# Mixture-of-experts blocks of falling width, taken in an order found on chip

## What was changed

Experts 0 and 1 keep blocks of 320 slots at the start. The other 14 are sorted on chip by their row counts, largest first, and take blocks of 320, 320, 312, 304, 296, 288, 280, 272, 264 and then five times 256 slots. The matmuls, evictions, splits, row loads and scatters go over a block's own width; a block of 256 has two pieces of rows instead of three. Rows over an expert's width go to the overflow loop, whose table now counts with each expert's own width. The order is made on VectorE right after the routing, and SyncE and ScalarE read each block's expert from it. The loops over the blocks are unrolled.

```diff
+    FIXED = 2
+    SORTED = E - FIXED
+    LEAST, STEP = 2 * P, 8
+    widths = [B] * FIXED + [max(LEAST, min(B, B + STEP - STEP * s)) for s in range(SORTED)]
-    EXTRAS = N * TOPK // B
+    EXTRAS = N * TOPK // (LEAST + 1)
...
+    def expert_of_block(eng, s):
+        if s < FIXED:
+            return s
+        return eng.value_load(turn_i[0:1, s - FIXED:s - FIXED + 1], min_val=FIXED, max_val=E - 1)
...
+        def order_experts():                      # vector, ahead of block 0
+            dve.wait_ge(order_consts, 2)
+            square = [1, SORTED, SORTED]
+            do(nc.vector.scalar_tensor_tensor(out=key[:, :], in0=ahead[0:1, FIXED:E], scalar=float(E), in1=key_off[:, :],
+                                              op0=ALU.mult, op1=ALU.add))
+            do(tt(larger[:, :, :], key[:, :].unsqueeze(1).to_broadcast(square), key[:, :].unsqueeze(2).to_broadcast(square), ALU.is_gt))
+            do(red(out=place[:, :], in_=larger[:, :, :], axis=AX.X, op=ALU.add))
+            do(tt(chosen[:, :, :], place[:, :].unsqueeze(1).to_broadcast(square), turn[:, :].unsqueeze(2).to_broadcast(square),
+                  ALU.is_equal))
+            do(tt(chosen[:, :, :], chosen[:, :, :], number[:, :].unsqueeze(1).to_broadcast(square), ALU.mult))
+            do(red(out=turn_fp[:, :], in_=chosen[:, :, :], axis=AX.X, op=ALU.add))
+            nc.vector.tensor_copy(turn_i[:, :], turn_fp[:, :]).then_inc(turns_ready, 1)
...
         def find_extras():
             dve.wait_ge(const_ready, 1)
+            do(tt(chosen[:, :, :], place[:, :].unsqueeze(2).to_broadcast([1, SORTED, SORTED]),
+                  turn[:, :].unsqueeze(1).to_broadcast([1, SORTED, SORTED]), ALU.is_equal))
+            do(tt(chosen[:, :, :], chosen[:, :, :], room_of[:, :].unsqueeze(1).to_broadcast([1, SORTED, SORTED]), ALU.mult))
+            nc.vector.memset(room[:, 0:FIXED], float(B))
+            do(red(out=room[:, FIXED:E], in_=chosen[:, :, :], axis=AX.X, op=ALU.add))
+            nc.vector.memset(room_step[:, E - 1:E], 0.0)
+            do(tt(room_step[:, 0:E - 1], room[:, 1:E], room[:, 0:E - 1], ALU.subtract))
+            do(tt(starts[:, :, :], starts[:, :, :], room[:, :].unsqueeze(2).to_broadcast([1, E, MOST]), ALU.add))
...
+            do(tt(ended_n[:, :, :], ended[:, :, :], room_step[:, :].unsqueeze(1).to_broadcast([1, EXTRAS, E]), ALU.mult))
+            do(red(out=room_fp[:, :], in_=ended_n[:, :, :], axis=AX.X, op=ALU.add))
+            do(tt(room_fp[:, :], room_fp[:, :], room[:, 0:1].to_broadcast([1, EXTRAS]), ALU.add))
...
-            do(ts(before_fp[:, :], before_fp[:, :], float(B), float(B), ALU.mult, ALU.add))
+            do(ts(before_fp[:, :], before_fp[:, :], float(B), None, ALU.mult))
+            do(tt(before_fp[:, :], before_fp[:, :], room_fp[:, :], ALU.add))
...
-                last = nc.tensor.matmul(h_ps[c % 2][:, 0:B], w[:, i, at:at + P], x[:, i, k, :],
+                last = nc.tensor.matmul(h_ps[c % 2][:, 0:columns(s)], w[:, i, at:at + P], x[:, i, k, 0:columns(s)],
...
-        with sp.Fori(0, E // 2 - 1) as j:
-            for i in range(2):
-                ahead_two(2 * j + i, i)
+        for s in range(E - 2):
+            e = expert_of_block(sp, s + 2)
...
+            load_up(sp, e, s % 2)
...
+            load_rows(s + 2, e * region, s % 2)
...
+            load_down(sp, e, s % 2)
```

More of the change, by code:

```diff
@@ L304, in gpsimd @@
                                 pattern=[[1, P]], channel_multiplier=-1).then_inc(consts_ready, 1)
+        experts.order_consts(pool)
         NORM, PICK, SLOT = 12, 2, 8
@@ L854, in vector @@
         experts.split_up_low(dve, 1)
+        dve.wait_ge(last_step, routed(NT - 1, SLOTS))
     def tensor(pe):
@@ L1040, in attention_stage @@
     return Programs(sync, gpsimd, scalar, vector, tensor)
-FirstSteps = namedtuple("FirstSteps", "load_biases load_weights split_up_high split_up_low")
+FirstSteps = namedtuple("FirstSteps", "load_biases load_weights split_up_high split_up_low order_consts")
 def expert_stage(nc, ctx, shared, x1, w1, b1, w2, b2, slots_x, block_rows, region):
@@ L1062, in expert_stage, with width, pieces, pieces_to @@
     WC = W1C + W2C
[L1063 to L1066, removed]
-    EXTRAS = N * TOPK // B
-    PIECES = 2
-    assert B <= BANK and E % 2 == 0 and Q == WHOLE + 1
+    FIXED = 2
+    SORTED = E - FIXED
+    LEAST, STEP = 2 * P, 8
+    widths = [B] * FIXED + [max(LEAST, min(B, B + STEP - STEP * s)) for s in range(SORTED)]
+    Q = -(-B // P)
+    MOST = -(-(N - LEAST) // B)
+    EXTRAS = N * TOPK // (LEAST + 1)
+    PIECES = 2
+    assert B <= BANK and E % 2 == 0 and all(LEAST <= w <= B for w in widths)
+    def width(s):
+        return widths[s] if s < E else B
+    def pieces(s):
+        return [(at, min(P, width(s) - at)) for at in range(0, width(s), P)]
+    def pieces_to(s):
+        return sum(len(pieces(i)) for i in range(s))
+    def puts_to(q, s):
+        return 16 * sum(1 for i in range(s) if q < len(pieces(i)))
+    def loads_to(s):
+        return 16 * sum(1 + (width(i) % P > 0) for i in range(s % 2, s + 1, 2))
     w1_p = w1.rearrange("e (k p) h -> e p k h", p=P)
@@ L1093, in expert_stage @@
     assert end <= PROBS_AT
-    (x_in, yT, xT_hi, xT_lo, hT_hi, hT_lo), end = carve(
+    (x_in, yT, xT_hi, xT_lo, hT_hi, hT_lo, larger, chosen, key, place, turn_fp, room, room_step, room_fp,
+     expert_fp, before_fp, row_fp), end = carve(
         PROBS_AT, ("x_in_sb", P, (2, Q, WIDTH), F32), ("yT_sb", P, (2, DC, B), F32), ("xT_hi", P, (2, DC, B), F32R),
-        ("xT_lo", P, (2, DC, B), F32R), ("hT_hi", P, (2, HC, B), F32R), ("hT_lo", P, (2, HC, B), F32R))
+        ("xT_lo", P, (2, DC, B), F32R), ("hT_hi", P, (2, HC, B), F32R), ("hT_lo", P, (2, HC, B), F32R),
+        ("larger", 1, (SORTED, SORTED), F32), ("chosen", 1, (SORTED, SORTED), F32),
+        ("key", 1, (SORTED,), F32), ("place", 1, (SORTED,), F32), ("turn_fp", 1, (SORTED,), F32), ("room", 1, (E,), F32),
+        ("room_step", 1, (E,), F32), ("room_fp", 1, (EXTRAS,), F32), ("expert_fp", 1, (EXTRAS,), F32),
+        ("before_fp", 1, (EXTRAS,), F32), ("row_fp", 1, (EXTRAS,), F32))
     assert end <= VALUES_AT
@@ L1114, in expert_stage @@
     end_e = sb("end_e", [1, E], F32)
-    expert_fp = sb("expert_fp", [1, EXTRAS], F32)
-    before_fp = sb("before_fp", [1, EXTRAS], F32)
-    row_fp = sb("row_fp", [1, EXTRAS], F32)
     expert_i = sb("expert_i", [1, EXTRAS], I32)
@@ L1121, in expert_stage @@
     extras_i = sb("extras_i", [1, 1], I32)
+    key_off = sb("key_off", [1, SORTED], F32)
+    turn = sb("turn", [1, SORTED], F32)
+    number = sb("number", [1, SORTED], F32)
+    room_of = sb("room_of", [1, SORTED], F32)
+    turn_i = sb("turn_i", [1, SORTED], I32)
     h_ps = [shared.banks[0][:, i * BANK:(i + 1) * BANK] for i in range(2)]
@@ L1127, in expert_stage @@
     const_step, const_ready = sem("const_step"), sem("const_ready")
+    order_step, order_consts, turns_ready = sem("order_step"), sem("order_consts"), sem("turns_ready")
     step, table_ready, pool_waited = sem("step"), sem("table_ready"), sem("pool_waited2")
@@ L1141, in wait @@
             eng.wait_ge(s, value)
[L1143 to L1154, removed]
     def extras(eng, extra):
@@ L1164, in extras @@
                     for q in range(Q):
-                        eng.wait_ge(put[q], 16 * j + 16 * E)
+                        eng.wait_ge(put[q], 16 * j + puts_to(q, E))
+                        eng.sem_inc(extras_passed, 1)
                     extra(j, E + j)
@@ L1171, in expert_of, with order_consts_made @@
         return eng.value_load(expert_i[0:1, bass.ds(j, 1)], min_val=0, max_val=E - 1)
+    def expert_of_block(eng, s):
+        if s < FIXED:
+            return s
+        return eng.value_load(turn_i[0:1, s - FIXED:s - FIXED + 1], min_val=FIXED, max_val=E - 1)
+    def order_consts_made(pool):
+        nc.gpsimd.iota(key_off[:, :], pattern=[[-region, SORTED]], base=-region * FIXED, channel_multiplier=0,
+                       allow_small_or_imprecise_dtypes=True)
+        nc.gpsimd.iota(turn[:, :], pattern=[[1, SORTED]], base=0, channel_multiplier=0, allow_small_or_imprecise_dtypes=True)
+        nc.gpsimd.iota(number[:, :], pattern=[[1, SORTED]], base=FIXED, channel_multiplier=0, allow_small_or_imprecise_dtypes=True)
+        nc.gpsimd.iota(room_of[:, :], pattern=[[-STEP, SORTED]], base=B + STEP, channel_multiplier=0,
+                       allow_small_or_imprecise_dtypes=True).then_inc(order_step, 1)
+        pool.wait_ge(order_step, 1)
+        nc.gpsimd.tensor_scalar(room_of[:, :], room_of[:, :], float(B), float(LEAST), ALU.min, ALU.max).then_inc(order_consts, 1)
+        nc.gpsimd.tensor_scalar(key_off[:, :], key_off[:, :], float(E), float(E - 1 - FIXED), ALU.mult, ALU.add).then_inc(order_step, 1)
+        pool.wait_ge(order_step, 2)
+        nc.gpsimd.tensor_tensor(out=key_off[:, :], in0=key_off[:, :], in1=turn[:, :], op=ALU.subtract).then_inc(order_consts, 1)
     def load_up(sp, e, i):
@@ L1187, in load_biases, with columns @@
```

(190 more changed lines are left out.)

## What the kernel has to compute

```python
x = x + gnn(layernorm(x), x2, v, adj)             # x: 2048 x 256, 8 heads
xf = layernorm(x)
logits = xf @ Wg + bg                             # 16 experts
w, idx = top_k(logits, 2); w = softmax(w)
combine = einsum('tk,tke->te', w, one_hot(idx))
for e in range(16):
    h = gelu(xf @ W1[e] + b1[e])                  # 256 -> 1024
    y = h @ W2[e] + b2[e]                         # 1024 -> 256
    out = out + combine[:, e:e+1] * y
x = x + out
```

## The kernel as it stood

| | |
|---|---|
| time, median of 3 (lowest to highest) | 879.23 us (878.2 to 880.27) |
| profiled execution: time, span | 878.83 us, 876.9 us |
| mean granted TensorE clock | 0.972 |
| busy: PE, PEld, DVE, ACT, POOL | 94%, 82%, 79%, 74%, 34% |
| blocks worked off by the expert stage: scatters (L1291), weight loads | 48 (16 x 3), 32 (16 x 2) |

### Profiler output for the unedited kernel

How to read it: one execution, slowest core, us unless ns; L and a number is a source line. 1 busy time by engine, 2 the same in 40 slices (tenths; PEclk the granted TensorE clock), 3 DMA queues, 4 the chain that set the end, 5 groups by cost and what they waited for, 6 DMA issues and landing times. The chain is left out here.

```text
span 876.9 us, 25016 instructions
## 1 busy us (share of the span) xinstructions
PE 820.5 (94%) x8866; PEld 716.8 (82%) x8866; DVE 695.3 (79%) x1518; ACT 649.6 (74%) x1004; POOL 300.1 (34%) x681
## 2 busy tenths in 40 slices
PE   5799999999999999999999999856999999999992
PEld 4568888888888888888888888745999999999992
DVE  6888888888888888888888988647787887878860
ACT  5599989889989989989989989714566656556630
POOL 6121224434434434434434432330132422423333
PEclk9899999999999999999999999977999999999997
DMA  9911201202201202202202200443457657566312
GB/s 298 273 41 23 44 21 38 56 21 38 56 21 38 56 21 38 57 17 42 56 15 44 55 11 19 155 134 119 145 134 199 165 144 211 141 167 190 84 14 27
DMA packets 55847, 75.12 MB, mean 86 GB/s; under 512 B 5408, under 2 KB 48576, under 8 KB 55744
## 3 DMA queue, kind: packets, MB, share of 16 engines
q1 hardware_dynamic: 46016, 56.90, 20.8%
q0 software_dynamic: 9728, 16.86, 11.8%
HBM read 66.25 MB, written 16.92 MB: 95 GB/s over the span
## 5 line engine op out<-in xcount | busy, mean ns | idle before, releaser
L905 PE MATMUL ps<-ident,scores 128*128 128x128 f32 x2048 | 275.4, 278 | 3.3 <-DVE probsT L819 1.8
L905 PEld LDWEIGHTS ps<-ident,scores 128*128 128x128 f32 x2048 | 227.0, 141 | 54.3 <-ACT probsT L497 20.6
L471 ACT ACTIVATE scores<-scores,row_min 128x2048 f32<-128x2048 f32 x127 | 256.2, 2018 | 1.6 <-DVE row_min L704 1.6
L497 ACT COPY probsT<-ps 128x512 f32<-128x512 f32 x384 | 212.5, 588 | 59.4 <-PE ps L905 59.4
L704 DVE CUSTOM_DVE_ANT_0 scores<-ps,mask,row_min 128x1024 f32<-128x1024 f32 x128 | 164.4, 1284 | 31.2 <-DVE row_min L682 20.8
L682 DVE CUSTOM_DVE_ANT_0 scores<-ps,mask 128x1024 f32<-128x1024 f32 x128 | 156.5, 1223 | 35.5 <-PE ps L888 32.6
L888 PE MATMUL ps<-keysT,queriesT 96*128 96x512 f32 x512 | 155.5, 421 | 5.7 <-issue 2.4
L924 PE MATMUL ps<-probsT,values 128*32 128x128 f32 x4096 | 137.9, 276 | 0.8 <-DVE outT L826 0.8
L1291 POOL DMA_INDIRECT out<-y_sb,ids x48 | 73.7, 1536 | 167.6 <-DVE y_sb L1446 157.9
L1337 ACT ACTIVATE hid<-ps,b1T 128x320 f32<-128x320 f32 x128 | 67.6, 529 | 78.8 <-PE ps L1514 53.6
L924 PEld LDWEIGHTS ps<-probsT,values 128*32 128x32 f32 x4096 | 104.1, 109 | 21.8 <-issue 21.8
(11 more groups left out here) (201 smaller groups left out, 1083.1 us busy)
## 6 DMA issues: line engine op xcount, KB each, us to landing
w_raw<-in_L_ffn_W SPq DMA_DIRECT2D x32, 1024.0 KB, 7.3
mask<-in_adj POOLq DMA_DIRECT2D x16, 512.0 KB, 6.3
slots_x<-probsT SPq DMA_DIRECT2D x16, 260.0 KB, 6.9
x_in_sb<-slots_x SPq DMA_DIRECT2D x16, 260.0 KB, 2.7
scores<-in_L_gnn_x SPq DMA_DIRECT2D x4, 512.0 KB, 7.7
x_q<-in_x SPq DMA_DIRECT2D x16, 128.0 KB, 2.2
probsT<-in_x SPq DMA_DIRECT2D x1, 2048.0 KB, 14.6
values<-in_L_gnn_v SPq DMA_DIRECT2D x1, 2048.0 KB, 18.6
```

The lines of the kernel that those rows point to most:

```text
L471: nc.scalar.activation(buf, buf, ACT.Exp, bias=row_min[:, 1, g % 4:g % 4 + 1], scale=-1.0, accum_out=row_sum[:, bass.ds(t * H + g, 1)]).th ...
L497: nc.scalar.copy(probsT[:, g, BPG * grp:BPG * grp + BPG, :], t_ps[grp % 2][:, :].rearrange("p (c n) -> p c n", n=P)).then_inc(act_ev, 1)
L905: last = nc.tensor.transpose(t_ps[grp % 2][:, i * P:i * P + P], scores[:, h % SM, m:m + P], ident[:, :])
```

## Expected

TensorE, never idle from block 1 on, was taken as the bound, so columns are time. Savings of 27 us (columns, third pieces, scatter) less 5.5 (table, stalls) gave about 21 us off: 858 us, range 851 to 869.

## Timing with the edit

New time over old: 0.9708, so faster.

| | before | after |
|---|---|---|
| time, median (lowest to highest) | 879.39 us (878.2 to 880.27, 4 runs) | 853.39 us (853.05 to 854.69, 4 runs) |
| ratio, 95% interval | | 0.9708 (0.9691 to 0.9725) |
| profiled execution: time, span | 878.83, 876.9 us | 853.3, 851.6 us |
| scatters of the expert stage | 48 | 43 |

A forecast was written before the change was run, and what follows sets the result against it.

The forecast's parts named there:

- Matmuls cost by their columns: Expert blocks: 544 fewer columns x 96 matmuls x 0.46 ns are 24 us, taken as 22 us off.
- Weight loads could set a floor: TensorE's weight loads, busy 96.63 of 100 us, could leave nearly nothing won in matmuls: some 873 us; chance 6%.
- Five third pieces: Five blocks lose one of three pieces in their transposes: about 3 us off at 0.165 us a transpose.
- The table: Overflow table on VectorE in block 0, TensorE standing behind it: a dozen more operations add about 3.5 us.
- The sort is hidden: The ordering of experts falls into a gap of VectorE ahead of block 0; no time charged.
- VectorE stops TensorE in the narrow blocks: Narrow blocks, about 12.7 us each: VectorE's weight splits do not shrink, so some stalls return, say 2 us.
- One scatter fewer at the end: The end of the kernel has one indirect scatter fewer: about 1.6 us off.
- An overflowing expert: Counts fall slower than widths, one expert overflows; an unpipelined block adds some 35 us at the end: 893 us; chance 12%.

## Afterwards

### Why the prediction was right, and which of its terms were mis-sized

The prediction was 858 us, 851 to 869, with 86% on faster; measured were 853.39 us, 4.6 less. A stall of TensorE by VectorE that did not come is 2.0 us of the difference, and the third pieces of rows, worth 5.0 us instead of 3, are another 2.0; the other terms are off by 0.4 us or less each, some one way and some the other. The main cause is fewer columns on a TensorE that never idles from block 1 on: 544 of 5,120 columns, 96 matmuls each, 0.417 ns a column, are 21.8 us of the 26.0. With order, table and unrolled loops kept and all blocks at 320 slots, the kernel took 881.75 us: without the narrower blocks there is no gain.

Point by point:

- *Matmuls cost by their columns, 22 us off.* As forecast: 0.147 us at 320 columns, 0.120 at 256, so 21.8 us. About 13 ns of each do not shrink (0.147 less 320 x 0.417 ns). The Trainium skill, page "TensorE: Matmul & The Clock Gate", section "Back-to-back issue gap", gives N / 2.4 ns and 2.5 ns on top for an isolated matmul; the slope agrees with the 0.417 ns here, and the fixed part in this stream, where each matmul has its own weight load, is 13 ns.
- *Weight loads could set a floor, 6%.* They did not: with 256 columns TensorE's weight loads are busy for 27.00 of 27.00 us, and the matmuls still follow at 0.120 us. Whether they bind below 256 no run here shows.
- *Five third pieces, 3 us by counting transposes.* Rows go 128 to a piece, so a block of 256 has no third one. This term was too small. Without columns (64 x 96 x 0.417 ns = 2.56 us), a block of 256 is still 1.00 us shorter than one of 320, 12.38 against 15.94 us: 5.0 us in five blocks. With 264 slots instead of 256 in the last five blocks a block took 13.61 us, of which 0.32 are columns; so a third piece of only eight rows costs 0.91 us. Its four transposes, with two gaps of 0.17 us in the weight loads, took 0.67 us, as the count has it (4 x 0.165); what the count lacks are the six matmuls right behind the first transposes, which took 0.2 us more than six others. The Trainium skill states in "TensorEngine Tiling (Array Packing)", section "Key Properties", that changing the tiling mode drains TensorE; the gaps of 0.17 us would fit that rule, but no run here shows that a narrower weight load changes the mode.
- *The table, 3.5 us on the path.* Right in kind, 3.1 us in size: TensorE's wait in front of block 1 grew from 7.6 to 10.7 us, and with the old table put back the kernel took 850.25 us, 3.1 less.
- *The sort is hidden.* It took 2.3 us of a gap in which VectorE still waited 6.07 us afterwards.
- *VectorE stops TensorE in the narrow blocks, 2 us.* This step failed: VectorE rose to 44.41 of 50.00 us, 89%, in the narrower blocks, and TensorE never waited for it there. A high busy share alone was read as a wait.
- *One scatter fewer at the end, 1.6 us.* Too large: the end from the last down matmul on became 1.3 us shorter in all, and a third piece of eight rows put back, with its scatter, cost 0.5 us there.
- *An overflowing expert, 12%, 35 us.* No expert was over its width: 43 scatters are just the pieces of the 16 blocks. Had one been, it would have cost more: with the sort taken out, four overflow blocks added 176 us, 44 each.

One microsecond of the profiled gain belongs to none of this. After TensorE's wait in front of block 1 the granted clock is 0.50, the lower of its two levels (1.2 GHz), and in the changed kernel's profile it was back sooner: from the restart to the next transposes, the same work at 320 columns, took 9.7 us, but 10.8 before and 10.7 with all blocks at 320 slots. In windows of 4 us (length, busy PE, PEld, DVE, ACT, POOL, then the clock), first of the kernel before, which restarts at 611.0, then of the changed one, which restarts at 615.0:

```profile
610.00:614.00 4.00, 2.98 (x11) 2.98 (x12) 2.81 (x7) 1.43 (x3) 0.00 (x0) 0.50 0.43 105
614.00:618.00 4.00, 4.00 (x21) 4.00 (x20) 2.40 (x5) 2.48 (x4) 0.00 (x0) 0.65 0.64 244
```

```profile
614.00:618.00 4.00, 3.02 (x11) 3.02 (x12) 2.80 (x7) 1.43 (x3) 0.00 (x0) 0.50 0.39 109
618.00:622.00 4.00, 4.00 (x29) 4.00 (x28) 3.26 (x7) 2.44 (x4) 0.00 (x0) 0.97 0.64 241
```

The sum is then, of the 28.0 us that the blocks became shorter in the profile: 21.8 columns, 5.0 third pieces, 1.1 clock; 0.1 us is not accounted for. The first up matmul came 0.9 us later in the changed kernel's profile. Most of it is there before the sort begins: VectorE's last routing operation started at 582.3 us instead of 581.6, and in three more profiles of kernels with the order (all blocks at 320 slots, the old table, 264 slots instead of 256) at 582.1 to 582.3. Why it is later stays open.

### What to carry to other kernels

Where TensorE never idles, padding is time: price a narrower block by matmuls x columns x the slope between two widths, and a shorter tail of rows by the whole piece that it saves. Ask what one miss costs: an overflow block outside the pipeline took 44 us here, more than all narrower blocks together gave, so sorted widths pay only while the data keep inside them. Work that is made on one engine early in a stage is charged in full if the next block's weights queue behind it, as the 3.1 us of the longer table were here.

### What was not expected of the hardware

A piece of 8 rows costs TensorE nearly as much as one of 64: 0.91 us in blocks of 264 slots against 1.00 us in blocks of 320. So it is hardly paid by its rows. Two gaps of 0.17 us stand ahead of the narrower weight loads at 8 rows as at 64, and six matmuls right behind the transposes take 0.92 us at 264 slots and 1.08 at 320, where the next six take 0.72 and 0.88. What makes the gaps and the slower matmuls no run here shows.

The granted clock after a halt of TensorE does not return at the same moment: with the same work behind it, 9.7 us passed in the changed kernel's profile and 10.4 to 10.8 in the profiles of the four other kernels (the one before, all blocks at 320 slots, the old table, 264 slots) before the next transposes.
